# Two-layer transformer block on eight cores: the order of PE, ACT and DVE between layer 0 and the attention, and two small moves in the first tiles

## The chip, the cores and the metric

One Trainium2 chip, eight cores, one program on all of them; cores 0 to 3 lie on one die, cores 4 to 7 on the other. The time is device microseconds of the slowest core. Engines are named as in the profile: PE (TensorE, with PEld for its weight loads), DVE (VectorE), ACT (ScalarE), POOL (GpSimd) and SP (SyncE, which here only issues DMAs; its rows are named SPq).

## What is computed

x has 2 x 1024 rows of 512. With n(x) the row-wise normalization, two layers follow one another:

- layer 0: x1 = x + A0(n(x)) + F0(n(x)). A0 works within each row: it makes q, k, v with biases, takes for each row a 16 x 16 softmax of the products of q and k over the heads, and multiplies it by v. F0 is a linear layer (weight W, the "feed-forward weight") plus a low-rank term, of which a gate with four scores picks the rank: `probs = softmax(x @ gate_w.T + gate_b)`, top 1 of the ranks 8, 16, 32 and 64.
- layer 1: x2 = x1 + A1(n(x1)) + F1(n(x1)). A1 is causal attention over the 1024 rows of a batch, with 32 heads of 16 and rotary position tables, followed by an output projection. F1 is a mixture of four low-rank experts, two of which count for a row.

All inputs and outputs are float32.

## The kernel before

**Tiling.** Four cores share a batch. Each core computes layer 0 and the keys and values of layer 1 for all 1024 rows, in eight tiles of 128 rows (t = 0 to 7), and queries, attention and output for its own two tiles (OWN = 0 and 4). Products that need more precision than one pass gives are made from a high and a low part: ACT writes the high part, PE or the DVE subtracts it, and the rest is the low part. So a projection is 12 matmuls (`project`, L576): eight with the high part of x, four with its low part. A function handed to it in `between` runs in front of the matmul of that number.

**Engines.** Each engine has its own hand-written list of work, in order; an instruction that waits for a semaphore holds all behind it on its engine.

**Layer 0, tile t.** PE: the feed-forward product into `b_p2`, the transposition of tile t+1 (`turn1`), then its projection `project1` (q, k, v, low rank and gate, L576 with 452 columns). DVE: `routing(t)` adds the biases and makes the mask of ranks (L1144 to L1154); ACT: `rank_columns(t)` writes the columns that the mask lets through (midm, L938); PE transposes them (`turn_mid`, L663) and closes the tile's feed-forward sum, which the DVE adds to x (`first_sum`, L1159). POOL makes the products of A0 in two halves each (`products_qk` L490, `products_av` L501); the DVE reduces them (`scores0` L1193, `attended` L1175) and adds the result to x (`second_sum`, L1180 and L1185). `stats(t, n)` (L1134 to L1139) on the DVE, `rstd_of` on POOL (L461, L463) and `normal(t, n)` on ACT (L947) make the normalized row of layer n. The feed-forward weight comes in four chunks c; ACT writes two copies of each (L1058, L1059), the DVE the low part (L1394), and PE's tile 0 waits for each chunk's low part.

**Layer 1, per tile r.** `turn2(r)` transposes the normalized tile, `sub2` takes its high part off, `project_k(r)` and `project_v(r)` follow. Keys and queries are turned by the rotary tables on the DVE (`rope`, L1216 to L1224). Each of the ten results is a "job" (JOBS): q4 are the queries of tile 4, k5, k6 and k7 the keys of tiles 5 to 7. PE transposes it (`turn_job`), ACT writes three bf16 parts (`job(n, k)`, k = 0, 1, 2, L957) and PE takes the first two off in between (`sub_job`). SP writes the parts to memory (`write_parts`, L397) and loads them as stacked operands `q_stk` and `k_stk` (L328, L335); k6's parts go from POOL and k7's from SP straight into group 0's stack (`last_keys`, L353).

**Attention.** Eight groups u of four heads. A "piece" ("S", u, n) is one score matmul of 128 queries by 512 keys (L746), for the row maximum on the DVE (`row_max`: L1409 with the mask, L1411 without). Pieces 0 to 3 are own tile 0 with the first 512 keys, 4 to 7 own tile 4 with the first 512 keys, 8 to 11 own tile 4 with the last 512. Pieces lie in a ring of three banks: a piece waits for the row maximum of the piece three before it. ("SHIFT", u) turns the maxima into two rows that SP copies into `q_stk` (L343). ("X", u, kb) are the scores of key tile kb again, transposed (L774, L780), ACT's exponential follows (L1097), and ("PV", u, kb) is the product with the values (L794). `attention_plan()` makes one list PLAN of these for all engines; its first EARLY pieces are spread by hand into the last projections of layer 1 (`early_pieces`, `piece`), and START entries of the rest stand ahead of the first X. EARLY_AT says how many row maxima the DVE does ahead of `rope(k6)`, between it and `rope(k7)`, and after.

Piece S(0, 8) is the first that needs the last 512 keys of group 0, and so k7's parts; what it waits for is written out (L740 to L744):

```python
elif u < FIRST and n == SECOND:
    pe.wait_ge(second_in[u], 16 * NPARTS)
    if u == 0:
        pe.wait_ge(k6_in, 16 * NT)
        pe.wait_ge(k7_in, 16 * NT)
```

Of the kernel before, what the change touches and what calls it, by code (L numbers as in the profile page):

```python
# [28 lines left out]
T = SEQ // P  # L29
# [17 lines left out]
HG = 4  # L47
# [65 lines left out]


def attention_plan():
    ahead = ([("S", 0, n) for n in range(SECOND)] + [("S", 1, n) for n in range(HG)])[:EARLY]


    queue = [("S", u, n) for u in range(GROUPS) for n in range(len(PIECES)) if ("S", u, n) not in ahead]
# [30 lines left out]

PROJECT_AT = ((GROUPS - 2) * T + 5, (GROUPS - 2) * T + 9)
DONE_C = CH - 1
EARLY, START = SECOND + HG, 10
PLAN = attention_plan()
S_EVENTS = [e for e in PLAN if e[0] in ("S", "SHIFT", "OUT", "TURN")]
S_AT = {e: n for n, e in enumerate(S_EVENTS)}
# [8 lines left out]


WO_AT = GROUPS - FIRST + 1
EARLY_AT = (0, 5, EARLY - 5)

def build(nc, x_d, wq0_d, w0r_d, biases_d, wff_d, lb0_d, wq_d, wk_d, wv_d, wo_d, w1m_d, lb1_d,  # L170
          cos_d, sin_d, mask_d, out_d):
    ctx = ExitStack()
    with ctx:
# [390 lines left out]
        def _(pe):  # L564
# [45 lines left out]
            def project_k(r, between={}):  # L610

                if r == 0:
                    pe.wait_ge(S["wk_r"], 1 + CH)
                pe.wait_ge(S["xn2h_r"], r + 1)
                if r == T - 1:
                    pe.wait_ge(S["x1_r"], T)
                else:
                    after(pe, S["roped_r"], JOBS.index((r - 1, "k")) + 1 if r else 0)
                project(b_own if r == T - 1 else b_k, xn2_pair(r), wk_p, ("k_full", "xn2l_r", r + 1), between)
# [17 lines left out]
            def sub2(r):  # L637
                pe.wait_ge(S["xn2h_r"], r + 1)
                take_off(b_tr2, negr, xn2_pair(r)[0][:, :, :], "t2_sub")
# [199 lines left out]
            def early_pieces(n):  # L839
                for _ in range(n):  # L840
                    score_piece(*next(early)[1:])
# [7 lines left out]
            for name in ("midt_r", "qkv_r", "midm_r", "x1a_r"):  # L849
                pe.wait_ge(S[name], T)  # L850
            pe.wait_ge(S["stair_r"], 1)
            early_pieces(2)
            turn_job(q4)
            project_k(T - 2, {1: lambda: sub2(T - 2), 7: lambda: sub_job(q4, 0), 9: piece, 11: lambda: sub_job(q4, 1)})
            project_v(T - 2, {3: lambda: turn2(T - 1), 5: lambda: turn_job(k5), 9: lambda: sub_job(k5, 0)})
            project_k(T - 1, {1: lambda: sub2(T - 1), 3: lambda: sub_job(k5, 1), 5: piece, 6: lambda: turn_job(k6), 8: piece,
                              9: lambda: sub_job(k6, 0), 11: piece})
            piece()
            project_v(T - 1, {1: lambda: sub_job(k6, 1), 4: piece, 8: lambda: turn_job(k7), 9: piece, 11: lambda: sub_job(k7, 0)})
            early_pieces(2)  # L860
            sub_job(k7, 1)
            early_pieces(1)

            for name in ("xn2l_r", "v_r"):
                pe.wait_ge(S[name], T)
# [44 lines left out]
        def _(act):  # L910
# [145 lines left out]
            for c in range(CH):  # L1056
                act.wait_ge(wff_in[c], 16)
                sc.copy(high_ps[:, c, :], raws[1][:, c, :])  # L1058
                sc.copy(wff_p[0][:, c, :], raws[1][:, c, :]).then_inc(S["wff_r"], 1)  # L1059
                if c == 1:  # L1060
                    rank_columns(0)
            normal(1, 1)
            for t in range(T):
# [11 lines left out]
            values(T - 3)  # L1075
            job(q4, 1)
            job(q4, 2)
            normal(T - 1, 2)
            job(k5, 0)
            pair2(T - 1, 0)  # L1080
            job(k5, 1)
            pair2(T - 1, 1)
            job(k5, 2)
            values(T - 2)
            for k in range(3):
                job(k6, k)
            for k in range(3):
                job(k7, k)
            values(T - 1)
# [35 lines left out]
        def _(dve):  # L1125
# [144 lines left out]
            def step(t):  # L1270
# [22 lines left out]
                elif t == 1:  # L1293
                    sums(b)
                    attended(b, 0)
                    first_sum(t)
                    attended(b, 1)
                    second_sum(b)
                    routing(t + 1)
                    stats(b, 2)  # L1300
                    low_of(t, 0)
                    low_of(t, 1)
# [84 lines left out]
            dve.wait_ge(S["bias_r"], 1)  # L1387
            dve.wait_ge(S["wq_sum"], CH + 1)
            for c in range(CH):
                if c == 1:  # L1390
                    routing(0)
                    stats(1, 1)
                dve.wait_ge(S["wff_r"], c + 1)
                v.tensor_tensor(wff_p[1][:, c, :], raws[1][:, c, :], ps[:, 3 + c, :], ALU.subtract).then_inc(wff_low, 1)  # L1394
# [159 lines left out]
```

## Time and profile before

| | us |
|---|---|
| three runs | 267.51, 265.91, 267.66; median 267.51 |
| profiled execution | 267.36 |
| its slowest core (core 4), first to last instruction | 265.6 |
| the other cores | 258.9 to 264.3 |
| busy on core 4: PE, DVE, ACT, POOL | 230.3, 200.0, 128.6, 123.6 |

The profiled execution is 0.15 us under the median, and it is 1.76 us longer than the span of its slowest core. All times in the rows below count from the first instruction of the core that they are of: core 4 where no other is named.

### The profile page before, as it was taken

To read this page: it belongs to the slowest core of one execution; us is meant where nothing else is said; L and a number is where in the kernel's file an instruction comes from. 1 tells how busy PE (TensorE), PEld (TensorE's weight loads), DVE (VectorE), ACT (ScalarE), POOL (GpSimd) and SP (SyncE) were. 2 spreads that over 40 slices of the span, in tenths; PEclk is the share of its full clock that TensorE was granted. 3 is DMA by queue.
4 is the path that set the end of the run, shared out by engine and by line. 5 is a ranking of instruction groups with operands and counts; after the bars stand their busy time and mean duration, and the time that the engine had idled before them with its cause. 6 is when DMAs were issued, how large, how long until landed. Compare 5 with 4: busy or idle time off the path is not lost.

```text
span 265.6 us, 4774 instructions; the slowest of 8 cores (258.9 to 265.6 us)
## 1 busy us (share of the span) xinstructions
PE 230.3 (87%) x1633; PEld 156.0 (59%) x1633; DVE 200.0 (75%) x492; ACT 128.6 (48%) x240; POOL 123.6 (47%) x125
## 2 busy tenths in 40 slices
PE   4569886999999999999888794669999999999974
PEld 1345655688767878778565652136665566566542
DVE  1577599799999998968899556747998999893101
ACT  2464871662746455360524353025664765866220
POOL 4008591796487879989240559800010101145000
PEclk9997996899999999999999798558999999999995
DMA  5987049410022202023159335571662673100002
GB/s 136 282 238 254 0 80 238 122 41 0 11 51 60 59 0 62 0 63 57 29 92 179 84 80 107 114 154 24 129 135 49 122 151 116 48 0 3 0 2 79
DMA packets 31112, 22.91 MB, mean 86 GB/s; under 512 B 22158, under 2 KB 25518, under 8 KB 30704
## 3 DMA queue, kind: packets, MB, share of 16 engines
q1 hardware_dynamic: 30400, 21.92, 34.1%
q0 software_dynamic: 688, 0.69, 1.4%
q8 instruction: 13, 0.21, 0.4%
q14 instruction: 11, 0.09, 0.2%
HBM read 17.91 MB, written 4.46 MB: 84 GB/s over the span
## 4 chain that ended last, share of the span: by engine, by line
PE 60%; DVE 19%; DMA 6%; issue 6%; ACT 4%; SPq 4%; POOL 0%; DVEq 0%; ACTq 0%
PE ps L576 22%; PE ps L794 8%; PE ps L746 8%; PE ps L774 7%; PE ps L582 4%; DVE ps L1175 3%; DMA raw<-in_w0r 3%; PE ps L684 2%; PE ps L588 2%; DMA k_stk<-kparts 2%; PE ps L834 2%; SPq L353 2%; PE ps L780 1%; DVE stat L1134 1%; DMA kparts<-part 1%
## 5 line engine op out<-in xcount | busy, mean ns | idle before, releaser
L1097 ACT ACTIVATE probs<-ps 128x1024 f32<-128x1024 f32 (+3 forms) x64 | 43.8, 708 | 45.4 <-PE ps L774 30.5
L1409 DVE CUSTOM_DVE_ANT_0 masked<-ps,stair 128x512 bf16<-128x512 f32 x64 | 42.0, 687 | 14.1 <-PE ps L746 13.5
L746 PE MATMUL ps<-k_stk,q_stk 96*128 96x512 bf16 x96 | 35.4, 419 | 7.9 <-DMA k_stk<-part 4.1
L554 POOL TENSOR_SCALAR_AFFINE_SELECT probs<-probs 128x512 f32<-128x512 f32 x16 | 10.2, 635 | 64.5 <-ACT probs L1097 64.5
L490 POOL TENSOR_TENSOR prod_qk<-qkv 128x1024 f32<-128x1024 f32 x16 | 37.9, 2378 | 4.2 <-DVE ps L1193 3.2
L501 POOL TENSOR_TENSOR prod_av<-pe,qkv 128x1024 f32<-128x1024 f32 x15 | 35.7, 2398 | 7.5 <-ACT pe L982 7.5
L774 PE MATMUL ps<-q_stk,k_stk 98*128 98x256 bf16 (+5 forms) x256 | 32.0, 241 | 0.0
L461 POOL TENSOR_TENSOR rstd<-vare,neg_half 128x1 f32<-128x1 f32 x16 | 8.8, 550 | 42.4 <-DVE vare L1139 39.4
L774 PEld LDWEIGHTS ps<-q_stk,k_stk 98*128 98x128 bf16 x256 | 20.9, 101 | 11.6 <-issue 3.1
L794 PE MATMUL ps<-probs,vpad 128*32 128x256 f32 (+5 forms) x512 | 23.9, 306 | 0.0
L957 ACT CAST part<-ps 128x512 bf16<-128x512 f32 x30 | 17.5, 584 | 12.8 <-PE ps L588 6.2
L1411 DVE TENSOR_REDUCE pmx<-ps 128x1 f32<-128x512 f32 x32 | 20.0, 682 | 2.3 <-PE ps L746 2.3
L1193 DVE TENSOR_REDUCE ps<-prod_qk 128x128 f32<-128x1024 f32 x16 | 19.4, 1210 | 2.0 <-POOL prod_qk L490 1.9
L746 PEld LDWEIGHTS ps<-k_stk,q_stk 96*128 96x128 bf16 x96 | 8.4, 101 | 19.4 <-issue 8.4
L1175 DVE TENSOR_REDUCE ps<-prod_av 128x64 f32<-128x1024 f32 x16 | 19.1, 1217 | 0.1
L780 PE MATMUL ps<-identb,stair 128*128 128x88 bf16 x96 | 17.9, 207 | 0.0
L576 PE MATMUL ps<-wff_hi,xn_hi 128*128 128x512 f32 x32 | 15.3, 479 | 2.7 <-DVE wff_lo L1394 2.3
L947 ACT ACTIVATE xn<-xs,nmr,rstd 128x512 f32<-128x512 f32 x16 | 13.1, 816 | 9.4 <-POOL nmr L463 9.4
L794 PEld LDWEIGHTS ps<-probs,vpad 128*32 128x32 f32 x512 | 12.2, 109 | 6.1 <-issue 0.9
L582 PE MATMUL ps<-ident,xn 128*128 128x128 f32 x64 | 11.4, 307 | 4.0 <-ACT xn L947 2.9
L1134 DVE BATCH_NORM_STATS2 stat<-xs 128x6 f32<-128x512 f32 x16 | 11.0, 689 | 4.3 <-DMA xs<-in_x 4.0
L576 PE MATMUL ps<-w_lo,xn_hi 128*128 128x452 f32 x32 | 14.1, 441 | 0.0
(178 smaller groups left out, 523.2 us busy)
## 6 DMA issues: line engine op xcount, KB each, us to landing
kparts<-part SPq DMA_DIRECT2D x16, 192.0 KB, 3.4
xs<-in_x SPq DMA_DIRECT2D x8, 256.0 KB, 6.5
k_stk<-kparts SPq DMA_DIRECT2D x4, 384.0 KB, 4.8
k_stk<-kparts SPq DMA_DIRECT2D x11, 128.0 KB, 4.4
k_stk<-kparts SPq DMA_DIRECT2D x7, 192.0 KB, 4.3
raws<-in_wq SPq DMA_DIRECT2D x4, 256.0 KB, 5.5
raws<-in_wff SPq DMA_DIRECT2D x4, 256.0 KB, 7.9
raws<-in_wk SPq DMA_DIRECT2D x1, 1024.0 KB, 9.1
```

Of the source, the lines that this page charges most:

```text
L490: g.tensor_tensor(prod_qk[:, d:d + h], q[:, d:d + h].unsqueeze(2).broadcast_to([P, h, HD, HKV]), k.unsqueeze(1).broadcast_to([P, h, HD, HK ...
L501: g.tensor_tensor(prod_av[:, d:d + h], pe0[:, d:d + h].unsqueeze(2).broadcast_to([P, h, HKV, HD]), val.unsqueeze(1).broadcast_to([P, h, HK ...
L576: last = te.matmul(bank, xt[a][:, c, :], w[k][:, c, 0:n], start=(i == 0), stop=(stop and i == len(pairs) - 1))
L582: last = te.matmul(bank[:, c * P:(c + 1) * P], src[:, c * P:(c + 1) * P], ident[:, :], start=(c == 0), stop=(c == CH - 1), is_transpose=True)
L746: te.matmul(bank, q_stk[u % NSTK][0:KR, h, qt * P:(qt + 1) * P], k_stk[u % NSTK][0:KR, h, kh * HALF:(kh + 1) * HALF], start=True, stop=Tru ...
L774: last = te.matmul(view[:, b, j * 256 + q0:(j + 1) * 256], k_stk[slot][0:KR + 2, 2 * b + j, kb * P:(kb + 1) * P], q_stk[slot][0:KR + 2, 2 ...
L780: last = te.matmul(view[:, b].rearrange("p (j q) -> p j q", j=2)[:, :, q0:q1], stair[:, k0:k0 + P], identb[:, q0 - at:q1 - at].unsqueeze(1 ...
L794: last = te.matmul(po[j * OW:(j + 1) * OW, q0:QS], vpad[:, kb, (u * HG + j) * VW:(u * HG + j) * VW + OW], probs[:, n % P_RING, j, q0:QS], ...
L1097: sc.activation(probs[:, n % P_RING, :, q0:QS], src, ACT.Exp, scale=SM_SCALE).then_inc(S["x_read"], 1)
L1175: v.tensor_reduce(att_p[:, d:d + h], prod_av[:, d:d + h], AX.X, ALU.add).then_inc(S["att_r"], 1)
L1409: v.tensor_tensor_reduce(masked[:, k % 2, :], src, stair[:, :], 1.0, -3.0e38, ALU.add, ALU.max, col).then_inc(S["s_read"], 1)
L1411: v.tensor_reduce(col, src, AX.X, ALU.max).then_inc(S["s_read"], 1)
```

## The change

1. Tile 0: ACT's `rank_columns(0)` comes after the feed-forward weight's chunk 2 (before: after chunk 1). On the DVE `routing(0)` comes ahead of chunk 2's low part and `stats(1, 1)` ahead of chunk 3's (before: both ahead of chunk 1's).
2. Tile 1, DVE: `routing(2)` comes ahead of `second_sum(0)`.
3. PE's last projections: `turn2(7)` leaves `project_v(6)` and stands behind it; k5's, k6's and k7's turns stand elsewhere; 16 early pieces instead of 12, and they are other ones.
4. ACT: k5's three parts and k6's first part come earlier against `normal(7)`, the two halves of tile 7 and `values(6)`.
5. The plan: early are pieces 0 to 3 of groups 0, 1 and 2 and then 4 to 7 of group 0 (before: 0 to 7 of group 0, 0 to 3 of group 1); nine entries instead of ten stand ahead of X(0, 0). Ahead of the first X stand 24 pieces instead of 21; the first piece that needs the last 512 keys of group 1, S(1, 8), now comes behind X(0, 0). The DVE does six instead of five row maxima between `rope(k6)` and `rope(k7)`, and ten instead of seven after it.

```diff
-    ahead = ([("S", 0, n) for n in range(SECOND)] + [("S", 1, n) for n in range(HG)])[:EARLY]
+    ahead = [("S", u, n) for u in range(3) for n in range(HG)] + [("S", 0, n) for n in range(HG, SECOND)]
...
-EARLY, START = SECOND + HG, 10
+EARLY, START = 4 * HG, 9
...
-EARLY_AT = (0, 5, EARLY - 5)
+EARLY_AT = (0, 6, EARLY - 6)
...
-            early_pieces(2)
+            early_pieces(3)
             turn_job(q4)
-            project_k(T - 2, {1: lambda: sub2(T - 2), 7: lambda: sub_job(q4, 0), 9: piece, 11: lambda: sub_job(q4, 1)})
-            project_v(T - 2, {3: lambda: turn2(T - 1), 5: lambda: turn_job(k5), 9: lambda: sub_job(k5, 0)})
-            project_k(T - 1, {1: lambda: sub2(T - 1), 3: lambda: sub_job(k5, 1), 5: piece, 6: lambda: turn_job(k6), 8: piece,
-                              9: lambda: sub_job(k6, 0), 11: piece})
+            project_k(T - 2, {1: lambda: sub2(T - 2), 7: lambda: sub_job(q4, 0), 11: lambda: sub_job(q4, 1)})
+            project_v(T - 2, {1: lambda: turn_job(k5), 7: lambda: sub_job(k5, 0)})
+            turn2(T - 1)
+            sub_job(k5, 1)
             piece()
-            project_v(T - 1, {1: lambda: sub_job(k6, 1), 4: piece, 8: lambda: turn_job(k7), 9: piece, 11: lambda: sub_job(k7, 0)})
+            project_k(T - 1, {1: lambda: sub2(T - 1), 3: lambda: turn_job(k6), 4: piece, 7: lambda: sub_job(k6, 0), 8: piece,
+                              11: piece})
+            project_v(T - 1, {1: lambda: sub_job(k6, 1), 3: piece, 6: piece, 8: piece, 9: lambda: turn_job(k7)})
+            piece()
+            sub_job(k7, 0)
             early_pieces(2)
             sub_job(k7, 1)
-            early_pieces(1)
+            early_pieces(3)
...
-                if c == 1:
+                if c == 2:
                     rank_columns(0)
...
             job(q4, 1)
             job(q4, 2)
+            job(k5, 0)
             normal(T - 1, 2)
-            job(k5, 0)
+            job(k5, 1)
             pair2(T - 1, 0)
-            job(k5, 1)
+            job(k5, 2)
             pair2(T - 1, 1)
-            job(k5, 2)
+            job(k6, 0)
             values(T - 2)
-            for k in range(3):
-                job(k6, k)
+            job(k6, 1)
+            job(k6, 2)
...
                     attended(b, 1)
+                    routing(t + 1)
                     second_sum(b)
-                    routing(t + 1)
...
-                if c == 1:
+                if c == 2:
                     routing(0)
+                elif c == 3:
                     stats(1, 1)
```

## Rows read from the trace of the kernel before

**Rows 1.** Cores: span and mean granted clock.
```profile
core 1: 264.3 us, clock 0.939
core 4: 265.6 us, clock 0.931
```

**Rows 2.** Windows of core 4: PE, PEld, DVE, ACT, POOL busy; granted clock; DMA share, GB/s.
```profile
60.00:75.00 15.00, 15.00 (x80) 11.86 (x79) 14.34 (x38) 6.92 (x15) 9.12 (x8) 1.00 0.12 27
148.00:149.00 1.00, 1.00 (x6) 0.90 (x5) 1.00 (x5) 0.00 (x0) 0.00 (x0) 0.50 0.42 97
200.00:225.00 25.00, 24.68 (x325) 15.02 (x321) 23.07 (x70) 13.97 (x24) 3.17 (x5) 1.00 0.45 99
```

**Rows 3.** Timeline of the DVE, tiles 0 to 2: start, length, line, [idle before <-releaser].
```profile
21.30 0.69 DVE L1394 TENSOR_TENSOR wff_lo<-raws,ps 128x512 fp32r<-128x512 f32 x1 [0.35 <-ACT wff_hi L1059]
...
27.25 0.68 DVE L1159 TENSOR_TENSOR xs<-xs,ps 128x512 f32<-128x512 f32 x1
29.35 0.42 DVE L1144 TENSOR_TENSOR qkv<-ps,biases 128x256 f32<-128x256 f32 x1 [1.42 <-PE ps L576]
...
39.15 0.30 DVE L1180 TENSOR_TENSOR ps<-ps,rc 128x128 f32<-128x128 f32 x1
...
40.28 0.42 DVE L1144 TENSOR_TENSOR qkv<-ps,biases 128x256 f32<-128x256 f32 x1
...
49.10 1.23 DVE L1193 TENSOR_REDUCE ps<-prod_qk 128x128 f32<-128x1024 f32 x1 [1.02 <-POOL prod_qk L490]
50.92 1.28 DVE L1367 TENSOR_TENSOR wq_lo<-raws,ps 128x512 fp32r<-128x512 f32 x2 [0.60 <-ACT ps L971]
```

**Rows 4.** Timeline of ACT, tiles 0 to 2.
```profile
18.53 0.18 ACT L938 ACTIVATE midm<-ps 128x8 f32<-128x8 f32 x1 [2.12 <-DVE rmask L1154]
...
30.64 0.18 ACT L938 ACTIVATE midm<-ps 128x8 f32<-128x8 f32 x1 [0.39 <-DVE rmask L1154]
...
41.54 0.18 ACT L938 ACTIVATE midm<-ps 128x8 f32<-128x8 f32 x1 [1.41 <-DVE rmask L1154]
```

**Rows 5.** The page's DMA issues: count, KB each, median us from issue to landing.
```profile
kparts<-part SPq DMA_DIRECT2D x16, 192.0 KB, 3.4
...
raws<-in_wff SPq DMA_DIRECT2D x4, 256.0 KB, 7.9
```

**Rows 6.** Timeline of core 4 between layer 0 and the attention, PE and DVE.
```profile
147.56 1.11 PE L582 MATMUL ps<-ident,xn 128*128 128x128 f32 x4 [2.31 <-ACT xn L947]
...
158.56 0.69 DVE L1224 TENSOR_TENSOR biases<-ps,ropes 128x512 f32<-128x512 f32 x1
...
159.41 0.60 PE L582 MATMUL ps<-ident,biases 128*128 128x128 f32 x4
...
166.59 2.67 PE L746 MATMUL ps<-k_stk,q_stk 96*128 96x512 bf16 x5 [4.14 <-DMA k_stk<-part]
```

**Rows 7.** Timeline of core 1's PE at the first and third of these places.
```profile
147.16 0.66 PE L582 MATMUL ps<-ident,xn 128*128 128x128 f32 x4 [2.30 <-ACT xn L947]
...
157.61 0.60 PE L582 MATMUL ps<-ident,biases 128*128 128x128 f32 x4
```

**Rows 8.** The chain of waits around the start of the attention: start, length.
```profile
158.63 0.94 PE ps L576 x4
159.57 0.45 PE ps L582 x4
...
175.78 0.85 PE ps L774 x4
...
187.27 0.43 PE ps L746 x2
```

**Rows 9.** SP's queue on core 4: k4's parts written, group 0's shift.
```profile
141.73 1.30 SPq L397 DMA_DIRECT2D kparts<-part  x2
...
171.11 0.71 SPq L343 DMA_DIRECT2D q_stk<-shift_t  x1
```

**Rows 10.** The page's costliest groups: busy, mean ns of one, idle before.
```profile
L1409 DVE CUSTOM_DVE_ANT_0 masked<-ps,stair 128x512 bf16<-128x512 f32 x64 | 42.0, 687 | 14.1 <-PE ps L746 13.5
```

## The prediction

> **What bounds the kernel now.** I read the cores first: the time is that of core 4, and core 1 ends 1.3 us sooner [rows 1], so what helps core 4 alone is worth 1.3 us at most. Then the windows. In the middle of layer 0 PE is busy all of 15 us and the DVE 14.34; in the attention PE is busy 24.68 of 25 [rows 2]. Work taken out of those stretches, or time won ahead of them, reaches the end. Between them lies a stretch that waits: in the timeline PE stands 2.31 us for tile 7's normalized row and 4.14 us for k7's keys [rows 6]. So I followed two places by their timelines: tiles 0 to 2, where DVE, ACT and PE wait for each other [rows 3, 4], and the end of layer 1 [rows 6, 7]. All sums are against the profiled execution, 267.36, whose core 4 took 265.6: 1.76 lie outside the span. It is 0.15 under the median, and I leave that out.
>
> **Tile 0.** ACT stands 2.12 us in front of the rank columns [rows 4]. Chunk 2's two copies, each about as long as a low part (0.69 [rows 3]), move into that gap, so chunk 3's copies start as soon as the columns are written, and its low part, now at 21.30 to 21.99, comes about 1.0 earlier; so do PE's last matmuls of the tile and tile 1's projection behind them. This needs chunk 2 in SBUF by about 16.4. No row shows its landing; such a load takes 7.9 us [rows 5], and it is issued with chunk 1, which is in use by then. If it came only after 18.5, nothing is won: 0 to 1.0, and I take 1.0. The price: the statistics of tile 1 stand behind one more low part, 0.69 long, and with them POOL's normalization and POOL's first products, for POOL's list has them in that order; the DVE's reductions follow. Its x sum of tile 0 ends at 27.25 + 0.68 + 0.69 = 28.6. The DVE's routing of tile 1 begins at 29.35 after a wait of 1.42 for PE [rows 3]; PE would now be ready at 28.3, so the routing begins at 28.6, 0.7 sooner. ACT had waited only 0.39 for its mask [rows 4]: what stands ahead on ACT (exponential and key weight copy) allows 0.4. Nothing moves ACT's earlier work, so 0.4 is what gets through to the key weight and the DVE's work behind it.
>
> **Tile 1.** The second sum of tile 0 stands from 39.15 to 40.28 in front of tile 2's routing [rows 3]. Passing it brings the mask, and ACT's rank columns at 41.54, for which ACT waits 1.41 [rows 4], 1.13 + 0.4 = 1.5 sooner. The DVE's sum of work is the same, so its own list gains nothing from that by itself. It gains at its next waits: 1.02 at 49.10 for POOL, whose products hang on the DVE's own scores and so move by 0.4 only, and 0.60 at 50.92 for ACT's copy of the query weight, which follows PE's chain from tile 2's columns (1.5 sooner), and so that wait goes. From there the DVE list gives 0.4 + 0.6 = 1.0, and with both engines full afterwards it stays. Late next is the DVE itself. Bounds: 0, if POOL holds, and 1.5, if PE's chain alone sets the pace. I take 1.0.
>
> **The end of layer 1.** Now nine matmuls of tile 6's values, k5's turn and a take-off stand behind tile 7's turn, which waits until 147.56. A matmul takes 0.235, a turn 0.45, a take-off or piece 0.22 [rows 8]: 9 x 0.235 + 0.45 + 0.22 = 2.8 us that now fill the gap of 2.31. k5's turn may overwrite the bank only when q4's last part is out, which costs some tenths, so I put tile 7's turn at 148.3, 0.75 later than now. Behind it: turn 0.45; take-off and piece 0.44; the copy of the high part on ACT, of which 0.4 shows; tile 7's keys 12 x 0.235 with two take-offs, k6's turn and three pieces, 2.82 + 0.44 + 0.45 + 0.66 = 4.37; nine matmuls of the values with a take-off and three pieces, 2.12 + 0.22 + 0.66 = 3.0. One wait is new: the tenth piece, S(2, 1), stands one matmul ahead of k7's turn, and its bank is free only after the seventh row maximum, which the DVE does after k7's rope. A maximum takes 0.69 [rows 10]; PE gets there at about the rope's end, so the wait is 0 to 0.8 and I take 0.45. Behind the waiting piece stand k7's turn, and with it ACT's parts, SP's stacking and S(0, 8); now the turn follows the rope (158.56 + 0.69) by 0.16, then by over 1. Sum: 0.45 + 0.44 + 0.4 + 4.37 + 3.0 + 0.45 = 9.1, so the turn is at 157.4 where it is now at 159.41 [rows 6]: 2.0 gained on core 4. Core 4 has part of that from the clock: after the gap its PE ran at 0.50, 1.2 GHz, around 148.5 [rows 2], and four transpositions took 1.11. Core 1 had the same gap of 2.30 and took 0.66 for them [rows 7]; there the same sum gives 147.16 + 0.75 + 9.1 = 157.0 against 157.61, 0.6 gained. What follows the turn (three parts on ACT, six stacking DMAs on SP, the write, the load of the second keys, the row maxima) has its order unchanged and moves along. Two covers: ten maxima after the rope take 10 x 0.69 = 6.9 from about 156.3, until 163.2, and S(0, 8), now at 166.59, comes at 164.6; without that 1.4 the shift of group 0 is late by what is missing. And k5's first part on ACT needs k4's parts written (SP's two issues from 141.73 to 143.0 [rows 9], 3.4 to land [rows 5]): 145.8 to 146.4, about when the part is due; later than that, it holds tile 7's normalization behind it on ACT, one for one.
>
> **The plan.** X(0, 0) starts at 175.78, right behind S(1, 8), which waited for group 1's second keys. Behind that load there are now 76 pieces and 64 X, and 72 and 63 afterwards. Four pieces at 0.215 [rows 8] are 0.86. X(0, 0) itself took 0.85 at half clock [rows 8], 0.43 in full-clock work; if its shift rows, issued at 171.11 [rows 9], land ahead of the second keys, it fits into PE's wait. 0.86 to 1.3; I take 1.3. The DVE (23.07 of 25) is rid of the same four maxima, so it doesn't take over.
> The Trainium skill's page DMA: Bandwidth & Descriptors (section "Queues, rings and completion order") speaks against the 0.43: a DMA's semaphore increment lands only after every earlier write of that DMA engine, so the shift, issued on SP behind the second keys, would not be seen ahead of them. No row shows the shift's landing; by this rule the sum is 0.43 smaller.
>
> **Sum.** Core 4: 1.0 + 2.0 + 1.3 = 4.3, so 261.3. Core 1: 1.0 + 0.6 + 1.3 = 2.9, so 261.4. Core 1 would be the slowest, and 261.4 + 1.76 = 263.2.
>
> **Rivals.**
> (a) The shift rows land no sooner than the second keys. For: both are issued on SP, the shift last, and X(0, 0) follows S(1, 8) without a gap. 263.2 + 0.4 = 263.6.
> (b) The front gives nothing: chunk 2 comes late, or POOL's first products, 0.69 later, set the pace of tiles 0 and 1. For: ACT's slack there is only 0.39. Against: 1.42 on the DVE. 264.2.
> (c) The end of layer 1 gives core 1 nothing, as k4's write or the wait at S(2, 1) is longer, and on core 4 the clock falls at another gap, so that it too gains 0.6 only: 265.6 - 1.0 - 0.6 - 1.3 + 1.76 = 264.5.
> (d) (b) and (c) together, with only the four pieces won on core 4: 265.6 - 0.9 + 1.76 = 266.5; the change then does little of what it is for.
> (e) Slower: PE's clock falls to 1.2 GHz in the stretch from tile 7's turn to k7's turn, which is now at full clock in its greater part. That stretch holds 8.3 us of work (9.1 less the waits of 0.4 and 0.45), which would take 16.6; the waits would be swallowed, so up to 7.4 more: 270.6. It decides from the point where more than 4.2 us of that work, half of it, runs at half clock. For: after a gap of 2.31 core 4 did fall. Against: that gap is filled, the new ones are 0.4 to 0.6 long, and core 1 did not fall after the same gap.
>
> **Chances.** Forecast 0.45 (its own range 262.2 to 264.2), (a) 0.15, (b) 0.11, (c) 0.13, (d) 0.08, (e) 0.08. A measurement of this kernel tells about 1%, 2.7 us, from no change, so "faster" means under 264.8: nearly all of the forecast and of (a), two thirds of (b), half of (c) make 0.71. "Slower" means over 270.2: (e) at its worst, with what I have not seen, 0.07. The rest, 0.22, is the same. The range goes from 260.6 (the front at its 1.5, core 1's end of layer 1 at a gain of 1.5, with the clock kept) to 266.3, nearly (d).
>
> **What would show it.** Right: chunk 3's low part about 1 us sooner; rank columns 2 about 1.5 sooner; no wait on the DVE at the first query weight part; no PE gap ahead of tile 7's turn, k5's turn ahead of it; k7's turn about 1 behind its rope; S(0, 8) with a wait of about 3; 24 pieces ahead of X(0, 0), and that ahead of S(1, 8). Wrong: POOL's first products at 21.1 with the routing of tile 1 not sooner than 29.3; k5's first part waiting for a DMA; a granted clock of 0.5 between 150 and 157; X(0, 0) that starts only together with S(1, 8).

## The result, and the profile after

The changed kernel took 263.45 us (median of 4 runs, 262.83 to 264.07) beside 266.94 for the kernel before in the same session (265.91 to 267.66): ratio 0.988, 95% interval 0.984 to 0.992. Its profiled execution took 262.86, with 261.1 inside the span. Some executions of the experiments are some per cent longer, with a lower granted clock on two or more cores; only the others are compared, two runs have too few of them for an interval, and in two profiles the two cores concerned are left out.

The cores view of the changed kernel:

```profile
core 1: 257.8 us, clock 0.967
...
core 4: 260.3 us, clock 0.967
...
core 6: 261.1 us, clock 0.967
```

Core 4, the slowest before [rows 1], is 5.3 us faster, core 1 6.5, and core 6 is now the last; it had been the fastest (258.9). Cores start the first tile at different times (the first rank columns stand between 16.9 and 18.5 in both kernels), so I compare stages and not absolute times. Core 6 after and core 4 before started alike (18.47 and 18.53).

Timelines of core 6 after, DVE, then ACT, then POOL, at the places of [rows 3, 4]:

```profile
20.20 0.69 DVE L1400 TENSOR_TENSOR wff_lo<-raws,ps 128x512 fp32r<-128x512 f32 x1 [0.17 <-ACT wff_hi L1063]
...
27.79 0.68 DVE L1164 TENSOR_TENSOR xs<-xs,ps 128x512 f32<-128x512 f32 x1
28.39 0.42 DVE L1149 TENSOR_TENSOR qkv<-ps,biases 128x256 f32<-128x256 f32 x1
...
38.33 0.41 DVE L1149 TENSOR_TENSOR qkv<-ps,biases 128x256 f32<-128x256 f32 x1
39.47 0.29 DVE L1185 TENSOR_TENSOR ps<-ps,rc 128x128 f32<-128x128 f32 x1
...
48.20 1.23 DVE L1198 TENSOR_REDUCE ps<-prod_qk 128x128 f32<-128x1024 f32 x1 [1.01 <-POOL prod_qk L490]
49.33 1.27 DVE L1372 TENSOR_TENSOR wq_lo<-raws,ps 128x512 fp32r<-128x512 f32 x2
```

```profile
18.47 0.18 ACT L942 ACTIVATE midm<-ps 128x8 f32<-128x8 f32 x1 [1.09 <-DVE rmask L1159]
...
30.02 0.16 ACT L942 ACTIVATE midm<-ps 128x8 f32<-128x8 f32 x1
39.59 0.18 ACT L942 ACTIVATE midm<-ps 128x8 f32<-128x8 f32 x1
...
144.58 0.58 ACT L961 CAST part<-ps 128x512 bf16<-128x512 f32 x1 [1.34 <-DMA kparts<-part]
145.12 0.81 ACT L951 ACTIVATE xn<-xs,nmr,rstd 128x512 f32<-128x512 f32 x1
```

```profile
21.00 4.69 POOL L490 TENSOR_TENSOR prod_qk<-qkv 128x1024 f32<-128x1024 f32 x2
```

The wait in front of the rank columns of tile 0 is halved, the last low part is 1.1 sooner, the routing of tile 1 stands right behind the x sum, and the waits at the rank columns of tiles 1 and 2 and at the query weight are gone. POOL pays 0.54. Core 4 before:

```profile
20.46 4.70 POOL L490 TENSOR_TENSOR prod_qk<-qkv 128x1024 f32<-128x1024 f32 x2
```

PE and SP of core 6 after, at the places of [rows 6, 8, 9]:

```profile
146.61 0.60 PE L582 MATMUL ps<-ident,xn 128*128 128x128 f32 x4
...
155.55 0.38 PE L746 MATMUL ps<-k_stk,q_stk 96*128 96x512 bf16 x1 [0.43 <-DVE pmx L1415]
...
155.99 0.60 PE L582 MATMUL ps<-ident,biases 128*128 128x128 f32 x4
...
163.29 2.67 PE L746 MATMUL ps<-k_stk,q_stk 96*128 96x512 bf16 x5 [3.37 <-DMA k_stk<-part]
...
171.45 1.03 PE L774 MATMUL ps<-q_stk,k_stk 98*128 98x256 bf16 x4 [2.67 <-DMA q_stk<-shift_t]
172.27 1.06 PE L746 MATMUL ps<-k_stk,q_stk 96*128 96x512 bf16 x2
...
184.56 0.22 PE L752 MATMUL ps<-identb,nshift 128*16 128x128 bf16 x1 [0.41 <-DVE nshift L1426]
...
204.30 0.22 PE L752 MATMUL ps<-identb,nshift 128*16 128x128 bf16 x1 [0.51 <-DVE nshift L1426]
```

```profile
167.80 0.70 SPq L343 DMA_DIRECT2D q_stk<-shift_t  x1
```

Tile 7's turn has no gap, four transpositions take 0.60, and the tenth piece holds k7's turn for 0.43. X(0, 0) waits for the shift's landing, and S(1, 8) follows it without a wait. New are two waits for the DVE at the transposes of the shifts of groups 2 and 4.

The table splits each profiled execution by four instructions of every core, as a mean over its cores: the first rank columns to the first query-weight low part (front); from there to k7's turn (middle); from there to the issue of group 0's shift; from there to the end of ACT's last read-out of the weighted sums, with the time lost at a low granted clock taken off (1 us at clock 0.50 loses 0.50). Ratios are against the kernel before, run beside each. It also counts the cores whose clock fell between the gap of tile 7 and k7's turn.

| kernel | ratio (95%) | front | middle | fallen | to shift | attention |
|---|---|---|---|---|---|---|
| before | 1 | 31.97 | 107.48 | 2 of 8 | 12.14 | 80.8 |
| changed | 0.988 (0.984 to 0.992) | 30.89 | 106.77 | 0 | 11.72 | 80.3 |
| front_only | 0.998 (0.995 to 1.001) | 30.89 | 107.93 | 4 of 8 | 11.73 | 80.9 |
| front_undone | 0.990 (0.986 to 0.994) | 31.50 | 106.67 | 0 | 11.71 | 80.2 |
| tile0_undone | 0.991 (0.987 to 0.994) | 31.50 | 106.74 | 0 | 11.78 | 80.4 |
| twelve | 0.989 (0.985 to 0.994) | 30.90 | 105.97 | 0 | 12.05 | 81.2 |
| x_behind | 0.984 (0.979 to 0.989) | 30.90 | 107.03 | 0 | 11.85 | 79.6 |
| shift_later (6 cores) | 0.983 (0.977 to 0.989) | 30.91 | 106.92 | 0 | 12.54 | 79.6 |
| second_keys_act (6 cores) | none | 30.92 | 106.84 | 0 | 11.96 | 80.2 |
| tenth_behind_x | 0.980 (0.976 to 0.984) | 30.94 | 106.10 | 0 | 11.75 | 79.7 |
| k7_split_x | none | 30.91 | 106.70 | 0 | 10.47 | 79.6 |
| best_x | 0.976 (0.970 to 0.982) | 30.94 | 105.84 | 0 | 11.08 | 79.3 |
| best_x_stats | 0.982 (0.977 to 0.987) | 31.51 | 105.84 | 0 | 10.68 | 79.4 |
| after_again | 0.988 (0.982 to 0.993) | 30.87 | 107.08 | 0 | 11.53 | 80.5 |

Before to changed, the mean span falls by 2.9: front 1.1, middle 0.7, to the shift 0.4, the rest 0.7. The 0.4 belongs to no edit: front_only, with the old order there, shows 11.73 too. The changed kernel stands twice in the table (changed and after_again); its two executions differ by 0.3 in the middle and by 0.2 in the attention, and smaller differences than these show nothing.

### The profile page after: what moved, and what is told of

It reads as the page before. It is cut to its first block, busy times and chain, and to the rows that moved or that the text cites. A ratio compares the mean times of both kernels' runs of the same rounds, so it can differ in the third digit from the quotient of the medians.

```text
span 261.1 us, 4775 instructions; the slowest of 8 cores (257.8 to 261.1 us)
## 1 busy us (share of the span) xinstructions
PE 226.0 (87%) x1633; PEld 152.3 (58%) x1633; DVE 200.1 (77%) x492; ACT 128.8 (49%) x240; POOL 123.5 (47%) x125
## 4 chain that ended last, share of the span: by engine, by line
PE 57%; DVE 19%; issue 6%; DMA 5%; POOL 5%; ACT 3%; SPq 3%; DVEq 0%; POOLq 0%; ACTq 0%
PE ps L576 22%; PE ps L794 7%; PE ps L746 7%; PE ps L774 6%; PE ps L582 3%; DMA raw<-in_w0r 3%; POOL prod_qk L490 3%; DVE ps L1198 2%; PE ps L588 2%; PE ps L834 2%; DVE masked L1415 2%; DVE ps L1180 2%; SPq L353 1%; DMA q_stk<-shift_t 1%; PE ps L684 1%
## 5 line engine op out<-in xcount | busy, mean ns | idle before, releaser
L774 PE MATMUL ps<-q_stk,k_stk 98*128 98x256 bf16 (+5 forms) x256 | 31.7, 239 | 2.7 <-DMA q_stk<-shift_t 2.7
L576 PE MATMUL ps<-wff_hi,xn_hi 128*128 128x512 f32 x32 | 14.6, 456 | 2.8 <-DVE xs L1164 1.6
L582 PE MATMUL ps<-ident,xn 128*128 128x128 f32 x64 | 10.4, 288 | 4.3 <-ACT xn L951 3.2
```

The lines of the kernel that those rows point to most:

```text
L576: last = te.matmul(bank, xt[a][:, c, :], w[k][:, c, 0:n], start=(i == 0), stop=(stop and i == len(pairs) - 1))
L582: last = te.matmul(bank[:, c * P:(c + 1) * P], src[:, c * P:(c + 1) * P], ident[:, :], start=(c == 0), stop=(c == CH - 1), is_transpose=True)
L774: last = te.matmul(view[:, b, j * 256 + q0:(j + 1) * 256], k_stk[slot][0:KR + 2, 2 * b + j, kb * P:(kb + 1) * P], q_stk[slot][0:KR + 2, 2 ...
```

## The experiments

**front_only**: the kernel before with the two edits of layer 0's first tiles.

```
-                if c == 1:
+                if c == 2:
                     rank_columns(0)
...
-                if c == 1:
+                if c == 2:
                     routing(0)
+                elif c == 3:
                     stats(1, 1)
...
+                    routing(t + 1)
                     second_sum(b)
-                    routing(t + 1)
```

> The kernel before with the two front edits alone (tile 0's routing behind one more low part, tile 2's routing ahead of the second sum). Theory: the front is worth its 1.1 to 1.3 us by itself. Counted from a core's first rank columns, the first query-weight low part starts at 30.9 (before: 31.6 to 32.4; whole change: 30.9) without a wait, and the time falls by 1.0 to 1.3 us, ratio 0.995 to 0.996. The gap of 2.3 in front of tile 7's turn stays, and on one or two cores the granted clock may still fall to 0.5 behind it. Rival 1: a later wait takes it back, so the query weight is sooner but k7's turn is not, ratio 1.000. Rival 2: the front carries most of the whole change (3.5 us), ratio 0.988 to 0.990.

The front came out as expected, 30.89, but the time moved by 0.2% only, inside its interval. The middle shows one reason: PE still stands 2.31 in front of tile 7's turn, and on four cores the clock fell behind that gap, where it had been two. On them the middle takes 108.7, on the others 107.1 to 107.3. Core 1 of this run, timeline of PE and the window behind the gap (PE, PEld, DVE, ACT, POOL busy; granted clock; DMA share, GB/s):

```profile
144.73 1.03 PE L582 MATMUL ps<-ident,xn 128*128 128x128 f32 x4 [2.31 <-ACT xn L947]
```

```profile
145.00:146.00 1.00, 1.00 (x6) 0.91 (x5) 1.00 (x4) 0.00 (x0) 0.00 (x0) 0.50 0.59 136
```

**front_undone**: the changed kernel without these two edits.

```
-                if c == 2:
+                if c == 1:
                     rank_columns(0)
...
-                if c == 2:
+                if c == 1:
                     routing(0)
-                elif c == 3:
                     stats(1, 1)
...
-                    routing(t + 1)
                     second_sum(b)
+                    routing(t + 1)
```

> The changed kernel with both front edits undone, so the new order at the end of layer 1 and the plan alone. Theory: the front's 1.2 are lost again (first query-weight low part 32.1 after the first rank columns), the rest stays: from there to k7's turn 106.7 on all cores, none of which has the granted clock at 0.5 ahead of k7's turn, while two of eight had it before and five of eight with the front edits alone, whose gap of 2.3 in front of tile 7's turn stays. Ratio 0.991 to 0.993. Rival: the clock's fall has nothing to do with the gap, and some cores show it here too; the time from the query weight to k7's turn is then 108.4 on them.

The five in this text is a miscount: in front_only it is four. No core has a fallen clock here, and the middle is 106.63 to 106.72 on all eight. Core 1 of this run at the same place:

```profile
145.33 0.60 PE L582 MATMUL ps<-ident,xn 128*128 128x128 f32 x4
```

```profile
145.00:146.00 1.00, 1.00 (x9) 0.71 (x7) 1.00 (x3) 0.15 (x2) 0.00 (x0) 1.00 0.42 96
```

The end of layer 1 and the plan are worth 1.0%, and the parts add up within their intervals (0.2 + 1.0 = 1.2). The front without its edits scatters: 31.1 to 32.4 over the 16 cores of the two kernels that have it, mean 31.7; with them it is 30.8 to 31.1 on all.

**tile0_undone**: tile 0's order as before, tile 2's routing sooner.

```
-                if c == 2:
+                if c == 1:
                     rank_columns(0)
...
-                if c == 2:
+                if c == 1:
                     routing(0)
-                elif c == 3:
                     stats(1, 1)
```

> The changed kernel with tile 0's order as before; tile 2's routing stays ahead of the second sum. Theory (the prediction's terms): the rank columns of tile 1 come 0.4 later again, those of tile 2 about 0.4 to 0.6 later, and the first query-weight low part 0.4 later (31.3 from the first rank columns against 30.9); time 0.4 above the changed kernel's, ratio to before 0.989. Rival 1 (POOL's price): POOL's first products, 0.6 sooner again, let the DVE's reductions of tile 0 go sooner, and the query weight comes no later or sooner than 30.9; ratio 0.986 to 0.988. Rival 2: tile 2's routing needs the other edit to bring anything, so all of the front's 1.2 is gone, 32.1; ratio 0.992.

The query weight comes 0.6 later (31.50), somewhat more than the 0.4, though POOL's first products are 0.6 sooner; so rival 1 falls. Tile 2's routing by itself brings the rank columns of tile 2 from 22.4 and 22.9 (after the first ones; front_undone and before) to 21.75. The query weight gains nothing that is shown: front_undone, which lacks this edit too, has the same 31.50, before 31.97, and both means are of a scatter. So rival 2 isn't excluded: this edit may need the other one to bring anything.

**twelve**: 12 early pieces, group 2's four back in the plan; the tenth, ahead of k7's turn, is no longer there.

```
-    ahead = [("S", u, n) for u in range(3) for n in range(HG)] + [("S", 0, n) for n in range(HG, SECOND)]
+    ahead = [("S", u, n) for u in range(2) for n in range(HG)] + [("S", 0, n) for n in range(HG, SECOND)]
...
-EARLY, START = 4 * HG, 9
+EARLY, START = 3 * HG, 9
...
-            project_v(T - 1, {1: lambda: sub_job(k6, 1), 3: piece, 6: piece, 8: piece, 9: lambda: turn_job(k7)})
+            project_v(T - 1, {1: lambda: sub_job(k6, 1), 3: piece, 6: piece, 9: lambda: turn_job(k7)})
...
```

> The changed kernel with 12 early pieces in place of 16: group 2's four stay in the attention's plan, and X(0, 0) stands where it does now. Theory formed from the two traces: the four pieces brought nothing, since in the changed kernel PE waits 0.41 and 0.51 for the DVE at the transposes of two groups' shifts that it did not wait for before, and what else it saved went into X(0, 0) and S(1, 8) changing places. From the start of X(0, 0) to the end it then takes the same time as now (cores 87.9 to 89.7), with fewer of these waits; and k7's turn comes 0.4 to 0.6 sooner, as the tenth piece no longer waits ahead of it. Time like the changed kernel's or 0.5 below it, ratio 0.986 to 0.988. Rival (the prediction's term): four pieces of 0.215 are back in a stretch in which PE is full, and X(0, 0) to the end is 0.86 longer; ratio 0.988 to 0.990.

My new theory fell, and the prediction's term held: the attention takes 81.2 against 80.3, so the four pieces are worth 0.9 there. But k7's turn comes 0.8 sooner without them, and the ratio is nearly the same: in this order they pay for themselves and no more. Against the kernel before (80.8) this run, in whose plan only START differs, is 0.4 slower; PE's waits behind the first X and up to 225 us, those over 0.1, are 0.7 to 0.9 in sum, before 0.3 to 0.5. So the move of X(0, 0) is suspected; x_behind tests it.

**x_behind**: X(0, 0) behind S(1, 8), as before; 16 early pieces.

```
-EARLY, START = 4 * HG, 9
+EARLY, START = 4 * HG, 10
```

> The changed kernel with X(0, 0) behind S(1, 8) again. Theory: the shift of group 0 lands about 3.4 after its issue and the second keys of group 1 about 3.8, so that S(1, 8) starts 3.8 after the issue and X(0, 0) 0.4 behind it, 4.2 after the issue in place of 3.4: X(0, 0) ends 0.8 later, S(1, 8) is done sooner by 0.4, and the net loss is 0.4 (half of it in clock); ratio 0.989. Rival (rival a of the prediction): the shift is seen only together with the second keys, S(1, 8) then starts at the same 3.4 after the issue, both orders end at the same point, and the time is that of the changed kernel; ratio 0.9877.

Both expectations were wrong: the attention takes 79.6, so 0.7 is won back. The ratio's interval still overlaps the changed kernel's, but the table bears the stage out: the five executions with X(0, 0) ahead and shifts and early pieces as changed take 80.2 to 80.5, the five with it behind 79.3 to 79.7. At the place itself nothing is odd. On core 3 the shift was issued at 168.44, S(1, 8) starts 3.7 behind and X(0, 0) 4.1 behind:

```profile
172.10 0.61 PE L746 MATMUL ps<-k_stk,q_stk 96*128 96x512 bf16 x1 [2.68 <-DMA k_stk<-kparts]
172.50 1.06 PE L774 MATMUL ps<-q_stk,k_stk 98*128 98x256 bf16 x4
```

In the changed kernel X(0, 0) starts 3.4 behind the issue on the mean, so it did gain some tenths there. On all cores the two waits of 0.41 and 0.51 at the shifts' transposes are absent; two others, of 0.17 and 0.43, stand in their place.

**shift_later**: X(0, 0) stays ahead; the shifts of groups 2 and later one event further back.

```
-        queue.insert(min(at + (2 if u else 1), len(queue)), ("SHIFT", u))
+        queue.insert(min(at + min(u + 1, 3), len(queue)), ("SHIFT", u))
```

> The changed kernel with the shifts of groups 2 and later one event further back in the plan; X(0, 0) stays ahead of S(1, 8). Theory formed from the runs so far: moving X(0, 0) ahead changed how the plan deals out the pieces behind it, so that the shifts of groups 2 and 4 stand too close behind their last piece and PE waits 0.41 and 0.51 for the DVE; these 0.92, and not the order of X(0, 0) and S(1, 8), are why the run with X(0, 0) behind was faster. Then both waits are gone here, X(0, 0) to the end takes 0.9 less than in the changed kernel, and the ratio is 0.984, as with X(0, 0) behind. Rival: the DVE is the bound in that stretch, other waits for row maxima take the place, and the ratio stays 0.987 to 0.988.

The attention takes 79.6: the loss is won back with X(0, 0) still ahead. The same sum of waits goes from 1.1 to 0.6 or 0.7, which accounts for 0.4 to 0.5 of the 0.7; where the rest lies is not shown. The plan deals pieces out by what lies behind START, so moving one event shifted later ones. In the printed plan three entries stand between group 4's last piece and its shift, and six with X(0, 0) behind; for group 2 it is seven in both, so there the place of the shift alone doesn't explain the wait.

**second_keys_act**: group 1's second keys in ACT's queue.

```
-            load_keys(sp, 1, HALF, SEQ, second_in[1])
...
             values(T - 1)
+            written(act, k5, k6, k7)
+            load_keys(act, 1, HALF, SEQ, second_in[1])
```

> The changed kernel with group 1's second keys loaded by ACT, which is idle there, in place of SP; SP's queue then has only the shift of group 0 at that point. It measures what X(0, 0) waits for. Theory (rival a of the prediction): the shift is seen late because it stands behind the second keys in one queue. X(0, 0) then starts 1.8 to 2.3 after the shift's issue in place of 3.0 to 3.8, the time that k7's last stacked row needs (1.8), and up to 1 us is gained. Rival: the shift needs its 3.4 by itself or shares the engines with the other loads; X(0, 0) stays 3.0 to 3.8 behind the issue, and the ratio stays 0.987 to 0.988.

The rival holds on the mean: X(0, 0) starts 2.0 to 4.5 behind the issue, mean 3.2, against 3.4; on one core of six it is in the theory's 1.8 to 2.3. That core, 2, the shift alone in SP's queue, and PE:

```profile
167.92 0.73 SPq L343 DMA_DIRECT2D q_stk<-shift_t  x1
```

```profile
169.95 1.03 PE L773 MATMUL ps<-q_stk,k_stk 98*128 98x256 bf16 x4 [1.11 <-DMA q_stk<-shift_t]
171.41 1.03 PE L745 MATMUL ps<-k_stk,q_stk 96*128 96x512 bf16 x2 [0.43 <-DMA k_stk<-kparts]
```

**tenth_behind_x** (on x_behind): the tenth piece behind k7's turn.

```
-            project_v(T - 1, {1: lambda: sub_job(k6, 1), 3: piece, 6: piece, 8: piece, 9: lambda: turn_job(k7)})
+            project_v(T - 1, {1: lambda: sub_job(k6, 1), 3: piece, 6: piece, 9: lambda: turn_job(k7)})
...
-            early_pieces(2)
+            early_pieces(3)
             sub_job(k7, 1)
```

> X(0, 0) behind S(1, 8) as in the run before, and the tenth early piece, S(2, 1), behind k7's turn in place of ahead of it. Theory (the prediction's new wait): the piece waits 0.43 for the seventh row maximum and takes 0.23, and the turn follows the rope; without it the turn follows the rope's end by 0.1 to 0.2 in place of 1.2, so k7's turn, ACT's parts, SP's stacking and S(0, 8) all come 0.8 to 1.0 sooner, and the ratio goes from 0.984 to 0.980 or 0.981. Rival: what follows the turn is paced by something else (the row maxima or the landing of the writes), S(0, 8) or X(0, 0) come no sooner, and the ratio stays 0.984.

As expected: the middle is 0.9 shorter, and the rest moves along. On core 0 the rope's last step starts at 153.66 and takes 0.69; the turn follows 0.4 behind its end:

```profile
154.74 0.60 PE L582 MATMUL ps<-ident,biases 128*128 128x128 f32 x4
```

**k7_split_x** (on x_behind): ACT issues two of k7's six stacking transfers.

```
-                    last_keys(sp, n, k7_in)
+                    last_keys(sp, n, k7_in, ((2, 4, 5), (1,)))
...
                 job(k7, k)
+            last_keys(act, k7, k7_in, ((), (3,), (0,)))
```

> X(0, 0) behind S(1, 8), and two of k7's six stacking transfers issued by ACT behind its own copies in place of by SP. Theory: SP's six issues of 0.6 to 0.8 (4.6 in sum) stand on the path from k7's turn to S(0, 8); with four on SP and two on ACT the last is issued about 1.3 to 1.6 sooner, S(0, 8) comes 5.8 to 6.2 after k7's turn in place of 7.2, k7's write and the second keys behind it come sooner too, and the ratio is 0.978 to 0.980. Rival: the landing, not the issue, sets the end, or issues on ACT take longer; S(0, 8) stays at 6.9 to 7.5 and the ratio at 0.984.

S(0, 8) comes 5.9 behind k7's turn (median), against 7.2, and the shift is issued 1.4 sooner. ACT's and SP's queues on core 0; in the changed kernel SP had all six, 4.63 long (core 6):

```profile
157.71 1.27 ACTq L353 DMA_DIRECT2D k_stk<-part  x2
```

```profile
156.04 3.23 SPq L353 DMA_DIRECT2D k_stk<-part  x4
159.32 1.30 SPq L397 DMA_DIRECT2D kparts<-part  x2
```

**best_x**, and **after_again** (the changed kernel on the same chip): x_behind, the two edits above, and k4's parts written ahead of group 3's first loads.

```
                 write_parts(n)
+                if n == JOBS.index((T // 2, "k")):
+                    load_queries(sp, FIRST - 1, 0, P, first_in[FIRST - 1])
+                    load_keys(sp, FIRST - 1, 0, HALF, first_in[FIRST - 1])
...
-                    for u in range(FIRST):
+                    for u in range(FIRST - 1):
```

> What helped so far put together on the changed kernel: X(0, 0) behind S(1, 8), the tenth early piece behind k7's turn, two of k7's stacking transfers on ACT, and k4's parts written ahead of group 3's first loads in SP's queue. Theory: they stand one behind the other on the same path, so they add: k7's turn 0.9 sooner, S(0, 8) another 1.3 sooner, and k5's first part no longer waits 1.2 to 2.1 for k4's write, which steadies tile 7's turn (0 to 0.6 from core to core). X(0, 0) starts 151.5 to 152 after the first rank columns in place of 152.8, and the ratio is 0.972 to 0.976. Rival: the row maxima, which end some 6 us behind the rope's end whatever PE does, or the write of k7 set X(0, 0), and the parts overlap: ratio 0.977 to 0.979, no better than the best single one.

> The changed kernel itself, on the chip of the two runs before, so that they can be compared with it: ratio 0.986 to 0.989.

0.976 against 0.988 for the changed kernel there, with intervals apart: this version beats both. Its profiled execution took 259.90. The middle is now 105.82 to 105.88 on every core; k4's write no longer shows on ACT on any core (core 1; the release is POOL's):

```profile
144.21 0.82 ACT L954 ACTIVATE xn<-xs,nmr,rstd 128x512 f32<-128x512 f32 x1 [0.51 <-POOL nmr L466]
```

The rival has a part of the truth, the parts overlap: from k7's turn to the shift it is 11.1 where k7_split_x alone has 10.5, and counted from the query weight S(0, 8) comes at 112.6 in both (median), though the turn is 0.9 sooner here. The row maxima are the reason on core 4 alone, where S(0, 8) no longer waits for a DMA. On the other seven it waits 1.9 to 3.1 for k7's stacking; on five of them ACT's second transfer lands last, 2.6 to 3.6 behind its issue, where it needs 1.8 to 2.3 in k7_split_x. Why it lands later no run shows. Core 4, then core 1:

```profile
161.08 2.67 PE L749 MATMUL ps<-k_stk,q_stk 96*128 96x512 bf16 x5 [1.35 <-DVE pmx L1421]
```

```profile
161.05 0.99 PE L749 MATMUL ps<-k_stk,q_stk 96*128 96x512 bf16 x3 [2.22 <-DMA k_stk<-part]
```

**best_x_stats**: tile 1's statistics back ahead of tile 0's routing.

```
                 if c == 2:
+                    stats(1, 1)
                     routing(0)
-                elif c == 3:
-                    stats(1, 1)
```

> The same, with tile 1's statistics back ahead of tile 0's routing on the DVE, so that POOL has its normalization sooner. It tests the price that the prediction put on POOL. Theory: POOL's products of tile 0 start 0.6 to 0.9 sooner, and as POOL and not PE now ends last ahead of the DVE's reductions of tile 0 and tile 1, the first query-weight low part comes 0.3 to 0.6 sooner, counted from the DVE's sum of the bias row (now 35.0). Rival: the routing and the rank columns stand 0.6 to 0.9 later behind the statistics, PE's projection of tile 1 with them, and nothing is won or up to 0.5 is lost.

POOL's products come 1.8 sooner, but the last low part 0.9 later, counted from the bias row's sum. On core 3 the query weight comes 0.6 sooner than in best_x's mean; on the others it is 0.7 to 3.5 later. These seven are the cores whose granted clock falls to 0.50 between 19 and 30 us, and the longer it stays, the later: about 3 us at 0.50 and 0.7 on cores 1 and 7, 7 and 1.3 to 1.5 on cores 0, 2 and 4, 10 and 3.4 to 3.5 on cores 5 and 6. Window 24 to 25 us, core 6, then core 3:

```profile
24.00:25.00 1.00, 1.00 (x4) 0.70 (x3) 0.43 (x2) 0.40 (x1) 0.00 (x0) 0.50 0.00 0
```

```profile
24.00:25.00 1.00, 1.00 (x5) 0.60 (x4) 0.97 (x2) 0.42 (x2) 0.45 (x2) 1.00 0.08 31
```

So POOL's price was about 0.6, by the one core whose clock held at that place, and it can't be taken back in this way.

## Why the prediction was right, step by step

**Tile 0.** Right. Chunk 3's low part is 1.0 sooner on every core (1.74 after the first rank columns, before 2.78). POOL pays 0.60, counted from the first rank columns. The routing of tile 1 was put at 28.6 and stands at 28.39; the rank columns of tile 1 are 0.56 sooner between the two cores that started alike, where 0.4 was taken. Rival (b) falls for the front itself: with both edits the stage is 1.1 (front_only against before) and 0.6 (changed against front_undone) shorter than without. That this reaches the time isn't shown (next paragraph). POOL's price, the rival's reason, shows in best_x_stats.

**Tile 1.** Right in direction, its size depends on the core. Tile 2's rank columns, put at 1.5, are 1.9 sooner between the like cores and 1.6 on the mean. The first query-weight low part is 1.1 sooner on the mean and 1.5, the upper bound, between the like cores; the wait of 0.60 is gone. What reaches the end is less than the 1.0 of the sum: front_undone against the whole change differ by 0.25%, some 0.6 us, front_only against before by 0.2%, and both differences are inside the intervals. One place where it goes is shown next.

**The end of layer 1.** Right nearly term by term. From tile 7's turn to k7's turn 9.1 were worked out and 9.38 measured; the wait at S(2, 1) was taken at 0.45 and is 0.43; the turn follows its rope by 1.2. In the middle stage the six cores without a fall gain some 0.3 (0.6 predicted for core 1), as the work from turn to turn is 0.3 longer than the sum; the two with one gain 1.9 (2.0 for core 4). The doubt about k4's write was justified: k5's first part waits 1.2 to 1.7 for it in the changed kernel. In x_behind the wait goes up to 2.1, and tile 7's normalization is then late one for one. Cores 3 and 4 of x_behind, whose middles are 106.64 and 107.45:

```profile
144.37 0.59 ACT L961 CAST part<-ps 128x512 bf16<-128x512 f32 x1 [1.29 <-DMA kparts<-part]
```

```profile
144.66 0.59 ACT L961 CAST part<-ps 128x512 bf16<-128x512 f32 x1 [2.12 <-DMA kparts<-part]
```

With the front undone the middle is 106.63 to 106.72; in after_again it is 107.08 on the mean. Here a part of the front's gain is lost, and best_x wins it back. So the first half of rival (c) came true in part: on four cores of x_behind and five of after_again the middle is as long as on the cores without a fall before, 107.1. Its second half and (e) fall: no core in the table of a kernel with the gap filled has a fallen clock there.

**The plan.** The sum, 1.3, is the term that was mis-sized; 0.6 was measured (80.8 to 80.3). Not the four pieces: they were taken at 0.86 and bring 0.9 (twelve) to 1.2 (x_behind against before). It was the 0.43 for X(0, 0): the move costs 0.4 (twelve against before) to 0.7 (changed against x_behind) in place of that gain. The step that failed is the count of what lies behind: I counted how many pieces and X stood there, and did not look at where the plan's rate then puts the shifts. With these one event later (shift_later) the loss is gone. Rival (a), 263.6, comes out near the measured time, but not by its reason: behind the shift's issue X(0, 0) starts 0.4 sooner than S(1, 8) did before, and with the second keys in another queue it needs its 3.2 all the same. The traces show landings of the second keys: in the changed kernel X(0, 0) starts 0.2 to 0.7 ahead of their last one on three of eight cores, and on core 2 of second_keys_act 1.4 ahead. Core 7 after, X(0, 0), and the three loads, issued at 164.8 to 166.1:

```profile
169.92 1.04 PE L774 MATMUL ps<-q_stk,k_stk 98*128 98x256 bf16 x4 [2.01 <-DMA q_stk<-shift_t]
```

```profile
DMA to landing us min/median/max: 3.7/3.8/4.5
```

The last of them landed at 170.6. The rule of the Trainium skill (page DMA: Bandwidth & Descriptors, section "Queues, rings and completion order") is that a semaphore increment lands only after every earlier write of that DMA engine, across its queues. The order that the prediction drew from it, the shift not seen ahead of the second keys, doesn't hold on these cores; and moving the keys to another queue is no test of a rule that holds across queues. Which DMA engines the two share, and what holds the shift for 3.2 us, no run separates.

Two readings of the prediction are off without bearing on the forecast. X(0, 0) starts at 175.57 on core 4, not at 175.78, where the row of the chain begins. And the low end of the range, 260.6, doesn't come out of the terms named for it: 264.3 - 1.5 - 1.5 - 1.3 + 1.76 = 261.8 for core 1; what a kept clock adds is not worked out.

**The slowest core.** 261.4 was forecast inside the span and 261.1 measured, but on core 6, not on core 1: an end that is a maximum over eight starts 1.7 us apart can't be read from one core's path. That the total fits is in part luck. On the mean over the cores the plan brought 0.7 less than its term and the end of layer 1 0.3 less on cores without a fall; 0.4 ahead of the shift, which belongs to no edit, and 0.4 less time lost at the low clock in the attention made up for most of it.

## What to carry to other kernels

Fill a gap in front of the engine whose clock can fall before shortening what stands ahead of it: the front's gain alone moved the time by 0.2%, inside its interval; the gap stayed, and in the profiled execution four cores instead of two lost clock behind it. When an event is moved in a generated order, print the order and look at every pair that waits for each other, not only at the moved place. A row's wait tells what to move next: the two best extra edits here (a piece that waits in front of a transposition, six issues on one queue) were plain in the timeline after.

## What the runs showed of the hardware beyond that

The granted clock of PE has a larger part in this kernel's scatter than I had assumed. With the old front, all 16 cores of before and front_undone have a stretch at 0.50 (1.2 GHz) between 37 and 49 us, 3 to 7 us long; PE has waited 3.1 us for the rank columns of tile 2 ahead of it. In the changed kernel that wait is 1.8 to 2.2 us; one core of eight has a fall there that begins at 38, and four have one that begins at 47 or later. Core 1, front_undone and then the changed kernel:

```profile
42.00:43.00 1.00, 1.00 (x4) 0.81 (x3) 1.00 (x3) 0.00 (x0) 0.00 (x0) 0.50 0.38 123
```

```profile
42.00:43.00 1.00, 1.00 (x4) 0.36 (x3) 1.00 (x2) 0.59 (x1) 0.00 (x0) 1.00 0.62 64
```

After the same gap of 2.31 us the clock fell on six of sixteen cores (before and front_only), so a gap of that length is not enough by itself to tell whether it will. The tail (ACT's last read-out to the end) takes 7.9 us, or up to 9.3 where the clock falls in it; that is 1.4 us of scatter in the end of any core, which no edit here addresses.

The longest stretch at the low clock is one that no edit here removes. On every core in the table the granted clock falls to 0.50 between 159 and 166 us, at about the time of PE's wait for k7's keys, and is back at 1.00 only 3 to 7 us behind the start of the first X: 15.4 us on the mean before, 13.2 in the changed kernel, 11.5 in best_x. Core 6 after, inside that stretch and just behind it:

```profile
165.00:166.00 1.00, 0.86 (x2) 0.11 (x1) 1.00 (x5) 0.00 (x0) 1.00 (x3) 0.50 0.13 28
...
177.00:178.00 1.00, 1.00 (x17) 0.36 (x9) 0.34 (x1) 0.65 (x1) 0.00 (x0) 1.00 0.02 8
```
